# Two-layer graph attention on one core: masks made in the layer-2 phase without a copy, and a reordered prologue

**Trace summary.** The page is one execution under the profiler, slowest core; times in us unless marked ns, Lnnn a source line. Parts: engine busy times, 40 slices in busy tenths (PEclk is TensorE's granted clock), DMA queues, the critical chain, the costliest instruction groups (busy, mean ns, idle before and its releaser), DMA issues.

```text
span 920.1 us, 24734 instructions
## 1 busy us (share of the span) xinstructions
PE 795.0 (86%) x9409; PEld 727.0 (79%) x9409; DVE 697.7 (76%) x1445; ACT 574.0 (62%) x1809; POOL 236.2 (26%) x327
## 2 busy tenths in 40 slices
PE   1537996999989999899989999899989999999491
PEld 1427885989888988899878988889888988988370
DVE  3469746988787977889777977889687977992471
ACT  1854868686748765686748765686758675653301
POOL 0000300130532225130522226130533225102333
PEclk9959999999999999999999999999999999999786
DMA  6314311533144131622144131633144132301211
GB/s 189 127 46 156 122 59 56 180 113 101 46 150 156 36 110 59 229 89 105 41 151 156 36 110 59 202 115 105 41 150 157 36 110 63 96 16 43 76 47 56
DMA packets 46736, 91.91 MB, mean 100 GB/s; under 512 B 5712, under 2 KB 32016, under 8 KB 45584
## 3 DMA queue, kind: packets, MB, share of 16 engines
q1 hardware_dynamic: 46608, 90.23, 29.7%
HBM read 73.27 MB, written 8.55 MB: 89 GB/s over the span
## 4 chain that ended last, share of the span: by engine, by line
PE 59%; ACT 11%; DVE 9%; issue 9%; DMA 5%; POOL 5%; SPq 1%; POOLq 0%; ACTq 0%; DVEq 0%
PE acc L552 12%; PE acc L553 12%; PE acc L554 12%; PE proj_ps L518 10%; DVE p L898 5%; DMA x_t<-in_x_dram 4%; PE proj_ps L494 4%; PE misc_ps L494 3%; PE htr_ps L502 3%; POOL rstd L841 2%; ACT raw L723 2%; PE xtr_ps L468 2%; POOL rstd L839 1%; ACT z L665 1%; POOL rstd L843 1%
## 5 line engine op out<-in xcount | busy, mean ns | idle before, releaser
L552 PE MATMUL acc<-v,p 128*128 128x129 f16 (+1 forms) x2560 | 508.5, 233 | 19.4 <-DVE p L898 18.4
L553 PE MATMUL acc<-v,p 128*128 128x129 f16 (+1 forms) x2560 | 507.7, 231 | 0.0
L554 PE MATMUL acc<-v,p 128*128 128x129 f16 (+1 forms) x2560 | 507.7, 232 | 0.0
L898 DVE SCALAR_TENSOR_TENSOR p<-G,ug,mask 128x1024 f32<-128x1024 f32 x256 | 326.4, 1278 | 8.1 <-DMA G<-g_rows 8.1
L552 PEld LDWEIGHTS acc<-v,p 128*128 128x128 f16 x2560 | 253.9, 99 | 28.3 <-issue 20.0
L553 PEld LDWEIGHTS acc<-v,p 128*128 128x128 f16 x2560 | 252.8, 99 | 14.9
L554 PEld LDWEIGHTS acc<-v,p 128*128 128x128 f16 x2560 | 251.1, 98 | 7.5
L850 POOL TENSOR_SCALAR_AFFINE_SELECT mask<-mask 128x128 int8<-128x128 int8 x64 | 71.7, 1120 | 351.2 <-DVE mask L891 351.1
L654 ACT ACTIVATE z<-acc,rden 128x128 f32<-128x128 f32 x256 | 91.4, 365 | 69.1 <-DVE rden L911 67.2
L518 PE MATMUL proj_ps<-w,hT 128*128 128x258 f32 x480 | 115.2, 382 | 8.1 <-ACT raw L770 6.7
L518 PEld LDWEIGHTS proj_ps<-w,hT 128*128 128x128 f32 x480 | 86.6, 190 | 21.8 <-ACT raw L770 7.7
(11 more groups left out here) (111 smaller groups left out, 1062.3 us busy)
## 6 DMA issues: line engine op xcount, KB each, us to landing
adj<-in_adj_dram SPq DMA_DIRECT2D x64, 512.0 KB, 4.4
G<-g_rows SPq DMA_DIRECT2D x40, 512.0 KB, 4.4
x_t<-in_x_dram SPq DMA_DIRECT2D x64, 128.0 KB, 4.3
mask<-mask SPq DMA_DIRECT2D x8, 1024.0 KB, 6.4
y<-in_x_dram SPq DMA_DIRECT2D x64, 128.0 KB, 2.4
out_dram<-y SPq DMA_DIRECT2D x64, 128.0 KB, 1.7
hT<-in_L_gnn_W_dram SPq DMA_DIRECT2D x2, 256.0 KB, 3.2
w<-in_L_gnn_W_dram SPq DMA_DIRECT2D x1, 512.0 KB, 7.4
```

What stands on the lines that cost most here:

```text
L552: nc.tensor.matmul(dst, p_hi, v_lo, start=(s == 0), stop=False)
L553: nc.tensor.matmul(dst, p_hi, v_hi, start=False, stop=False)
L554: return nc.tensor.matmul(dst, p_lo, v_hi, start=False, stop=(s == T - 1))
L898: nc.vector.scalar_tensor_tensor(out=p[:, (par + u) % 2, s, :], in0=G1[:, u % 2, :], scalar=ug1[:, par, 0, s * H + u:s * H + u + 1], in1=m ...
```

**Timings so far.**

| | before |
|---|---|
| median of 3 runs | 921.66 us (921.13 to 928.19) |
| the profiled execution's own time / its span | 921.86 us / 920.1 us |
| busy TensorE, VectorE, ScalarE, GpSimd | 795.0, 697.7, 574.0, 236.2 us |
| chain that ended last | PE 59%, ACT 11%, DVE 9%, issue 9%, DMA 5%, POOL 5% |
| TensorE busy in 40:50 / 50:60 / 60:75 us | 1.05 / 0.00 / 11.95 us |
| TensorE and VectorE busy in 600:710 us | 104.91 and 90.46 us |

**Computes.**

```python
def gat_layer(x, mask, W, a_src, a_dst, bias, concat):
    xl = (x @ W).reshape(B, N, H, F)
    asrc = jnp.einsum('bnhf,hf->bnh', xl, a_src)
    adst = jnp.einsum('bnhf,hf->bnh', xl, a_dst)
    e = jax.nn.leaky_relu(asrc[:, :, None, :] + adst[:, None, :, :], 0.2)
    e = jnp.where(mask[..., None], e, -1e9)
    attn = jax.nn.softmax(e, axis=1)
    out = jnp.einsum('bsdh,bshf->bdhf', attn, xl)
    ...
mask = (adj > 0) | jnp.eye(N, dtype=bool)[None]
h = jax.nn.elu(gat_layer(x, mask, W1, ..., concat=True))
h = gat_layer(h, mask, W2, ..., concat=False)
return _layernorm(x + h)
```

**Modification.** Four buffers of adj instead of two. The masks of graph i+1 are made in slots 31 to 38 (they were in slots 9 to 20), straight into the half of `mask` that layer 2 of graph i-1 has just used, so that the copy into `mask2` is gone; the diagonal is set by VectorE with the identity, instead of by GpSimd afterwards. In the prologue the parameters are loaded before x, the sums of squares of the projected values go from ScalarE to VectorE, ScalarE makes most of the high part of W1, and the low parts of the values alternate with the first weights.

```diff
+AR = 4
-        adj_t = [sb(f"adj{k}", [P, N], I32) for k in range(2)]
+        adj_t = [sb(f"adj{k}", [P, N], I32) for k in range(AR)]
-        mask2 = sb("mask2", [P, T, N], U8)
             def mask_slot(i, s):
-                return s + 1 if first(i, 0) else L_PROJ1[s]
+                if first(i, 0):
+                    return s + 1 if s < AR else L_GROW1 + s - AR
+                return S1 - 1 + s
+            def low1_slot(i, n):
+                return S1 - 1 + max(0, n - 2) if first(i, 0) else S1 + n
                 def load_adj(b, s, i):
-                    if not first(i, 0) or s >= 2:
-                        hold(sp, mask_compared, b * T + s - 1)
-                    sp.dma_start(adj_t[s % 2][:], ...).then_inc(adj_loaded[s % 2], 16)
+                    if not first(i, 0) or s >= AR:
+                        hold(sp, mask_compared, b * T + s - AR + 1)
+                    sp.dma_start(adj_t[s % AR][:], ...).then_inc(adj_loaded[s % AR], 16)
...
-                        if l1 and L == S1:
-                            hold(sp, p1_ready, S1 * (i + 1))
-                            if l2:
-                                hold(sp, p2_ready, i * T)
-                            sp.dma_start(mask2[:], mask[:, par, :, :]).then_inc(mask_copied, 16)
                         if nxt and L == 0 and not first(i, 0):
-                            for s in range(2):
+                            for s in range(AR):
                                 load_adj(i + 1, s, i)
                             for n in range(XR):
                                 load_x(i + 1, n, i)
-                        for s in range(2, T):
-                            if nxt and L == mask_slot(i, s - 2):
+                        for s in range(AR, T):
+                            if nxt and L == mask_slot(i, s - AR):
                                 load_adj(i + 1, s, i)
...
                 # SyncE, start(): params1 (W1, att_src1, att_dst1) first, then
+                    for n in range(XR):
+                        load_x(0, n, -1)
+                    for s in range(AR):
                         load_adj(0, s, -1)
...
                 # ScalarE
+                def high_part_w1():
+                    act.wait_ge(params1_loaded, 16 * 4)
+                    for c in range(KC):
+                        for cols in (slice(0, HF // 2), slice(WA, HF + NA)):
+                            nc.scalar.mul(w1s[:, c, 0, cols], w1_whole[:, c, cols], W1SCALE).then_inc(w1_high, 1)
                         for n in range(T):
-                            if nxt and L == proj1_slot(i, n)[0] + 1:
-                                take_norms1(i + 1, n, i)
+                            if nxt and not first(i, 0) and L == proj1_slot(i, n)[0] + 1:
+                                take_norms1(i + 1, n)
...
                 # GpSimd: add_own_edges and its calls are gone
...
                 # VectorE
                 def make_mask(b, par, s):
-                    if s == 0 and not first(b, 2):
-                        dve.wait_ge(mask_copied, 16 * (b - 1))
-                    nc.vector.tensor_scalar(mask[:, par, s, :], adj_t[s % 2][:], 0.0, None, ALU.is_gt).then_inc(mask_compared, 1)
+                    if not first(b, 2):
+                        dve.wait_ge(p2_ready, (b - 2) * T + s + 1)
...
+                    own = slice(s * P, (s + 1) * P)
+                    for cols in (slice(0, s * P), slice((s + 1) * P, N)):
+                        if cols.start < cols.stop:
+                            nc.vector.tensor_scalar(mask[:, par, s, cols], adj_t[s % AR][:, cols], 0.0, None, ALU.is_gt)
+                    nc.vector.scalar_tensor_tensor(out=mask[:, par, s, own], in0=adj_t[s % AR][:, own], scalar=0.0, in1=ident[:],
+                                                   op0=ALU.is_gt, op1=ALU.max).then_inc(mask_compared, 1)
                 def weights2(i, par, s):
                     nc.vector.scalar_tensor_tensor(out=p[:, par, s, :], in0=G2[:], scalar=ug2[:, 0, s:s + 1],
-                                                   in1=mask2[:, s, :], op0=ALU.max, op1=ALU.mult).then_inc(p2_ready, 1)
+                                                   in1=mask[:, 1 - par, s, :], op0=ALU.max, op1=ALU.mult).then_inc(p2_ready, 1)
+                def take_norms1(n):
+                    dve.wait_ge(v1_raw, n + 1)
+                    for k in range(2):
...
+                        half = raw1[:, n, k * D:(k + 1) * D]
+                        nc.vector.tensor_tensor_reduce(p[:, 0, 1, 0:D], half, half, 1.0 / VSCALE ** 2, 0.0, ALU.mult, ALU.add,
+                                                       norms[:, k, n:n + 1]).then_inc(norms1_ready, 1)
                         for n in range(T):
-                            if split and nxt and L == v1_slot(i, n):
+                            if split and nxt and L == low1_slot(i, n):
                                 low_part1(n, i + 1)
                 # start(): after the folds
-                        for c in range(KC):
-                            nc.vector.tensor_scalar(w1s[:, c, 0, :], w[:, c, :], W1SCALE, None, ALU.mult).then_inc(w1_high, 1)
+                        folded = slice(HF // 2, WA)
+                        nc.vector.tensor_scalar(w1s[:, :, 0, folded], w[:, :, folded], W1SCALE, None, ALU.mult).then_inc(w1_high, 1)
+                        low_part_xT(0, 0, -1)
+                        dve.wait_ge(w1_high, 2 * KC + 1)
```

More of the change, by code:

```diff
@@ L173, in one_pass @@
             w2_ready = sem("w2_ready")
-            adj_loaded = [sem(f"adj_loaded{k}") for k in range(2)]
+            adj_loaded = [sem(f"adj_loaded{k}") for k in range(AR)]
             x_loaded = [sem(f"x_loaded{k}") for k in range(XR)]
@@ L178, in one_pass @@
             mask_compared = sem("mask_compared")
-            mask_ready = sem("mask_ready")
             p1_ready = sem("p1_ready")
@@ L217, in one_pass @@
             G1_loaded = [sem(f"G1_loaded{q}") for q in range(2)]
-            mask_copied = sem("mask_copied")
             v1_scaled = sem("v1_scaled")
@@ L353, in load_adj @@
                 def load_adj(b, s, i):
-                    if not first(i, 0) or s >= 2:
-                        hold(sp, mask_compared, b * T + s - 1)
-                    sp.dma_start(adj_t[s % 2][:], adj[b, s * P:(s + 1) * P, :]).then_inc(adj_loaded[s % 2], 16)
+                    if not first(i, 0) or s >= AR:
+                        hold(sp, mask_compared, b * T + s - AR + 1)
+                    sp.dma_start(adj_t[s % AR][:], adj[b, s * P:(s + 1) * P, :]).then_inc(adj_loaded[s % AR], 16)
                 def load_G1(b, q):
@@ L428, in start @@
                         sp.sem_inc(out_stored[k], 16)
-                    for n in range(XR):
-                        load_x(0, n, -1)
                     w = w1_whole if split else w1[:]
@@ L700, in copy_raw1, with take_norms1 @@
                     nc.scalar.mul(raw1[:, n, HF // 2:HF], src_b[:, 0:HF // 2], unit1 * VSCALE).then_inc(v1_raw, 1)
-                def take_norms1(b, n, i):
+                def high_part_w1():
[3 more added lines that the diff above has]
+                            nc.scalar.mul(w1s[:, c, 0, cols], w1_whole[:, c, cols], W1SCALE).then_inc(w1_high, 1)
+                def take_norms1(b, n):
                     if split:
@@ L706, in take_norms1 @@
                         for k in range(2):
-                            if k == 1 or not first(i, 0) or n >= 1:
-                                act.wait_ge(norms1_ready, 2 * (b * T + n) + k)
+                            act.wait_ge(norms1_ready, 2 * (b * T + n) + k)
                             nc.scalar.activation(squares[:], raw1[:, n, k * D:(k + 1) * D], ACT.Square, scale=1.0 / VSCALE,
@@ L818, in body @@
                                 take_x_norms(i + 1, n)
+                        if split and first(i, 0) and L == 0:
+                            high_part_w1()
                         for n in range(T):
-                            if nxt and L == proj1_slot(i, n)[0] + 1:
-                                take_norms1(i + 1, n, i)
+                            if nxt and not first(i, 0) and L == proj1_slot(i, n)[0] + 1:
+                                take_norms1(i + 1, n)
                         if l1 and l2 and 0 <= L - L_HIGH2 < T:
@@ L844, in inverse_deviation @@
                                             ALU.mult, ALU.mult).then_inc(shift_ready, 1)
[L846 to L851, removed]
                 def bias_residual(b, d):
@@ L859, in body @@
                     for L in range(SLOTS + 1):
-                        for n in range(T):
-                            if nxt and L == mask_slot(i, n):
-                                add_own_edges(i + 1, 1 - par, n)
                         if l2 and 1 <= L - S1 <= T:
@@ L886, in make_mask @@
                 def make_mask(b, par, s):
-                    if s == 0 and not first(b, 2):
-                        dve.wait_ge(mask_copied, 16 * (b - 1))
```

(36 more changed lines are left out.)

**Outcome.** The edit cost 0.95% of the run time.

The changed kernel took 930.74 us (median of 15 runs, 928.14 to 932.68) against 921.58 us of the kernel before (15 runs, 918.03 to 928.19): a ratio of 1.0095, 95% interval 1.0076 to 1.0114. It is slower by 0.95%, or 9 us. The median of the kernel before was 921.6 to 925.5 us on the chips used, so the experiments are read by their ratio to the kernel before on the same chip, and differences in us are taken from these ratios.

What follows compares the result with a forecast made beforehand. VectorE and ScalarE taking turns were taken to bound the prologue, TensorE the steady state. The sum was 921.7 - 9 (prologue) + 18 (steady state) = about 930 us, range 914 to 942 us.

Steps and rivals of the forecast that it cites:

- a prologue 9 us shorter: Prologue: earlier folds and maximum, and low parts alternating with the first weights, together take 9 us off.
- a steady state 18 us longer: Steady state: 17 us for later x in six bodies, plus 1 us for masks crowding VectorE in layer 2.
- the rival, two extra blocks that cost next to nothing: Start of bodies: extra adj costs TensorE next to nothing, prologue gives 9 us or more: 912 us; faster by over 1%: 0.16.
- The stand: Start of six bodies: TensorE waits for x behind another 1 MB of adj, 2.6 to 3 us each, +17 us.
- The 1 us for a crowded VectorE: Layer-2 phase: masks crowd VectorE and may delay the last store and so the loads, +1 us in all.
- dropping the copy into the second mask buffer and GpSimd's step for the diagonal: Steady state: both are off the path, since TensorE sets the pace; dropping them brings nothing.
- Parameters first: Prologue: with x loaded behind the parameters instead of ahead, the folds start an estimated 3 us earlier.
- The low parts of the values by turns with the weights: Prologue: weights start about 9 us earlier but take 6 us longer over eight; some 4 to 5 us less.
- The squares on VectorE: Prologue: squares leave ScalarE but make VectorE the busy engine; the maximum comes perhaps 4 us earlier in all.

**Why the prediction was right.**

The forecast was 930 us from two terms, a prologue 9 us shorter and a steady state 18 us longer; 930.74 us were measured. Direction and main cause hold. That the sum came out to the us is luck: the prologue gained about 12 us and the steady state lost about 20, and the two errors cancelled. At 1.0095 the outcome is also just inside "within 1%", which had the smaller chance (0.38) than slower by over 1% (0.46).

**The main cause.** At the start of each body four blocks of adj, not two, stand ahead of the first block of x in SyncE's one stream of loads, and TensorE waits for x. With two blocks put back behind x the kernel fell from 1.0095 to 0.9857 of the kernel before, with all four behind x to 0.9684. A body took 103.3 us before, 107.3 with the change, 103.5 with two blocks ahead and 100.1 with none. So the rival, two extra blocks that cost next to nothing, has fallen. The Trainium skill, "DMA: Bandwidth & Descriptors", section Queues, rings and completion order, says that each DMA engine consumes the descriptors of a ring in ring order. The trace agrees, since the first transpose of x came 7.7 us after the first issue of adj with two blocks ahead and 10.4 us with four, in the mean of bodies 2 to 6.

**The stand, forecast at 2.6 to 3 us in six bodies.** The size was nearly right: x came 2.7 us later, and the wait grew by 2.4 us a body (24.9 - 12.9 us over five). The number of bodies was not: it is five, 2 to 6. In body 1 TensorE does not wait for x in either trace; the code suggests why (body 0 stores no y, so nothing holds SyncE there), but no run tests it. In body 0 the wait grew from 0.60 to 2.48 us at no cost that shows: with x first, and no such wait, the row of factors stored late in that body came at 117.18 us instead of 117.43.

**What the sum left out: the clock.** A longer stand also lets the granted clock fall from full to half level, and the first us of work behind it run at half speed: 30.6 us at half level in bodies 2 to 6 against 10.2 before. With the stand filled by 48 transposes that nobody reads, and x as late as ever, the clock stayed full and a body took 105.5 instead of 107.3 us. The kernel before paid for its own falls, so only the difference belongs to the change. It can be estimated from two runs with x loaded ahead of all adj, of the changed kernel (ratio 0.9684) and of the kernel before (0.981), whose bodies 2 to 6 have neither stand nor fall: a body of the changed kernel takes 7.25 us more than with x first (107.32 - 100.07), of which 4.98 are the stand; a body of the kernel before 3.69 us more (103.34 - 99.65), of which 2.58 are the stand. That leaves 2.3 and 1.1 us for the clock, so the change added about 1.2 us a body, 6 us in all, that the forecast put at nothing.

**The 1 us for a crowded VectorE.** With x first in both kernels a body still takes 0.4 us more with the change (100.07 and 99.65), with two blocks of adj ahead in both 0.2 us more (103.51 and 103.34): 1 to 2 us in all, in one profile each. The size was about right; that VectorE in the layer-2 phase is the cause, and not another part of the change, is not shown. Nor did dropping the copy into the second mask buffer and GpSimd's step for the diagonal shorten a body, as forecast. Stand 2.4, clock 1.2 and this 0.4 make up the 4.0 us that a body lost (by the way they are taken they have to), which is 20 us over five bodies where 18 were forecast.

**The prologue, forecast at 9 us.** It is worth about 12: with its old order put back and all else as changed the ratio rose from 1.0095 to 1.0227, and the store of the factors' row in body 0, of the kernel before and then of the changed one, comes 12.3 us earlier:

```profile
129.69 0.32 SPq L405 DMA_DIRECT2D g_rows<-grow  x1
```

```profile
117.43 0.32 SPq L403 DMA_DIRECT2D g_rows<-grow  x1
```

Parameters first brought 1.2 us at the folds between these two profiles, not 3; in the other two profiles with x ahead the folds start later, at 12.6 and 13.2 us, and in all those with parameters ahead between 9.3 and 9.9, so the 3 us were not far off. The low parts of the values by turns with the weights were forecast to bring 4 to 5 us, though the terms given, a start 9 us earlier and weights that take 6 us longer, leave only 3. The start was right (14.3 us, of which 5.4 come from the earlier maximum), but only five of the eight weights alternate and they take 3.2 us longer, which leaves 5.8; with the old order of the low parts the kernel lost 7 us. What was not forecast at all is that the four buffers matter there: VectorE waited 9.1 us for adj in the prologue before, 5.0 us with the changed prologue on two buffers, where only 5 us of the gain were left, and not at all with four. The squares on VectorE move the maximum by 2.1 us, too little to show in the time.

**Why the profile showed a lead of 9.7 us in body 1 and not 12.** In the one profile of the changed kernel 2.6 us were lost at the end of body 0, where TensorE only projects and waits for ScalarE in between. Its blocks of eight projections there, in the changed kernel:

```profile
133.35 2.91 PE L516 MATMUL proj_ps<-w,hT 128*128 128x258 f32 x8 [2.36 <-ACT raw L773]
137.19 3.78 PE L516 MATMUL proj_ps<-w,hT 128*128 128x258 f32 x8 [0.93 <-ACT raw L773]
```

and with two blocks of adj ahead of x:

```profile
134.25 2.01 PE L518 MATMUL proj_ps<-w,hT 128*128 128x258 f32 x8 [2.36 <-ACT raw L775]
137.19 1.98 PE L518 MATMUL proj_ps<-w,hT 128*128 128x258 f32 x8 [0.93 <-ACT raw L775]
```

The waits are the same, and the work takes 2.7 us more: the granted clock is at half level from 134.3 to 141.1 us in the first, and full in the second. Of the twelve profiles of this study six show the fall in this place, that of the kernel before with x first among them, and from the store of the factors' row in body 0 to that of the second layer's row in body 1 it is 1.5 to 2.8 us longer in just these (48.2 to 49.5 us, instead of 46.7 to 46.8). It is no effect of the change; what decides whether it comes stays open. It may be part of why the times of one kernel spread by several us, which was not tested.

**What to carry to other kernels.**

Where one engine issues all loads in order, deeper buffering of a tensor that is needed late goes ahead of the tensor that is needed first: order the issues by when they are needed, and ask for every added load what stands behind it. Here swapping two loops took 1.9% off the time of the kernel before, and made a change that lost 1% into one that wins 3.2%. When a stand of TensorE grows, add to its length the work behind it at the lower clock, and look at the granted clock in fine windows, since slices of 23 us hide it.

**What the runs showed of the hardware.**

A filling of useless transposes ahead of a wait made the kernel faster (ratio 1.0025 instead of 1.0095), because the granted clock stayed at its full level; a filling that ended 3.3 to 3.7 us before the data came kept nothing of it, in any of five bodies. The kernel before already fell to half clock behind stands of 2.0 to 3.4 us in three bodies of five (2.05, 2.22 and 3.36 us) and not in the other two (2.40 and 2.88), so a stand of that length may or may not cost the clock. With x first, and no stand, it fell in none of these bodies.
